# Rounding in the feed-forward part: integer conversions replaced by adding and subtracting a large constant

### Which function is being tuned?

```python
def act_quant(x):                       # per row, qb = 128
    scale = qb / clip(max(abs(x), -1), EPS)
    return clip(round(x * scale), -qb, qb - 1) / scale
def weight_quant(w):
    scale = 1.0 / clip(mean(abs(w)), EPS)
    return clip(round(w * scale), -1.0, 1.0) / scale
def bitlinear(x, w):   return einsum('bsh,oh->bso', act_quant(x), weight_quant(w))
def h_bitlinear(x, w): return einsum('bsh,oh->bso', act_quant(fwht(x)), weight_quant(w))
...
x = x + attn(layernorm(x))
h = layernorm(x)                                       # 256 x 512
inter = silu(bitlinear(h, w_gate)) * bitlinear(h, w_up)    # 256 x 2048
x = x + h_bitlinear(inter, w_down)
```

### Which lines change?

All integer tiles of the feed-forward part become f32 or bf16. Where a value was scaled and converted to an integer, it is now scaled and MAGIC (12582912.0) is added in f32; a clip and the subtraction of MAGIC follow. A block of w_gate or w_up takes three VectorE passes, not two, and they are spread over the steps i = 4 to 15. The sums and the mean of w_down come later in the head loop, its scaling by ScalarE comes after the loop, and its two VectorE passes for each block are placed before the second residual, between the gated products, and between the row maxima. ScalarE does the multiply-add for the second half of the second row tile of `y_sb`.

```diff
-        xi = at(rest + 11776, [QT, D], I16)
+        xi = at(rest + 11776, [QT, D], BF16)
-        ti = at(o_tail + 16384, [QT, I], I16)
+        ti = at(o_tail + 16384, [QT, I], BF16)
+        magic = small([1])
-        MEAN_AT = (0, 4, 12)
+        MEAN_AT = (0, 6, 14)
...
-                sp.wait_ge(tern, 2 * (KC if k < 3 else KC + 2))
+                sp.wait_ge(tern, 3 * (KC if k < 3 else KC + 2))
...
-            pe.wait_ge(tern, 16)
+            pe.wait_ge(tern, 24)
...
             def ternary(i):
-                c, step = i // 2, i % 2
+                c, step = i // 3, i % 3
...
                 if step == 0:
-                    dve.tensor_scalar(w.bitcast(I32), w, winv[:, a:a + 1], None, ALU.mult).then_inc(tern, 1)
+                    dve.tensor_scalar(w, w, winv[:, a:a + 1], MAGIC, ALU.mult, ALU.add).then_inc(tern, 1)
+                elif step == 1:
+                    dve.tensor_scalar(w, w, MAGIC + 1.0, MAGIC - 1.0, ALU.min, ALU.max).then_inc(tern, 1)
                 else:
-                    dve.tensor_scalar((wgb, wub)[a][k], w.bitcast(I32), 1.0, -1.0, ALU.min, ALU.max).then_inc(tern, 1)
+                    dve.tensor_scalar((wgb, wub)[a][k], w, -MAGIC, None, ALU.add).then_inc(tern, 1)
...
-            def round_down(k):
-                dve.wait_ge(wdch, k + 1)
-                dve.wait_ge(tern, 16)
-                dve.tensor_scalar(wdb[k], wd32[k].bitcast(I32), 1.0, -1.0, ALU.min, ALU.max).then_inc(wdv, 1)
...
-                return i - 4 if 4 <= i < 12 else None
+                return i - 4 if 4 <= i < 16 else None
...
-                if i >= NH + 1:
-                    round_down(i - NH - 1)
...
-            def to_units(dst, src, t):
-                return dve.tensor_scalar(dst, src, ascale[:, t:t + 1], 127.0, ALU.mult, ALU.min)
+            def to_units(src, t):
+                return dve.tensor_scalar(src, src, ascale[:, t:t + 1], MAGIC, ALU.mult, ALU.add)
+            def clip(dst, src):
+                return dve.tensor_scalar(dst, src, MAGIC + 127.0, -MAGIC, ALU.min, ALU.add)
...
+            def clip_down(k):
+                dve.wait_ge(wdch, k + 1)
+                dve.tensor_scalar(wd32[k], wd32[k], MAGIC + 1.0, MAGIC - 1.0, ALU.min, ALU.max).then_inc(wdclip, 1)
+            def round_down(k):
+                dve.wait_ge(wdclip, k + 1)
+                dve.wait_ge(tern, 24)
+                dve.tensor_scalar(wdb[k], wd32[k], -MAGIC, None, ALU.add).then_inc(wdv, 1)
+            clip_down(0)
+            round_down(0)
             for t in range(QT):
                 link(residual2(t))
...
-                to_units(xi[:, t, :], xn3[:, t, :], t).then_inc(xis, 1)
+                link(to_units(xn3[:, t, :], t))
+                clip(xi[:, t, :], xn3[:, t, :]).then_inc(xis, 1)
...
                     gated(4 * t + c)
-                    if t == 0 and c == 0:
-                        round_down(3)
+                    if t == 0 and c in (0, 2):
+                        clip_down(c // 2 + 1)
+                    elif t == 0 and c == 1:
+                        round_down(1)
...
                 for n, (lo, hi) in enumerate(zip(cuts, cuts[1:])):
+                    if (t, n) == (0, 0):
+                        clip_down(3)
+                    elif n == 1:
+                        round_down(t + 2)
                     dve.wait_ge(ye, 4 * t + hi)
...
                 scales_of(slice(t, t + 1))
+                dve.sem_inc(asc, 1)
                 for half in range(2):
                     part = slice(half * I // 2, (half + 1) * I // 2)
-                    to_units(ti[:, t, part], y_sb[:, t, part], t).then_inc(tis, 1)
+                    if half and t:
+                        dve.wait_ge(yun, 1)
+                    else:
+                        link(dve.tensor_scalar(y_sb[:, t, part], y_sb[:, t, part], ascale[:, t:t + 1], MAGIC,
+                                               ALU.mult, ALU.add))
+                    clip(ti[:, t, part], y_sb[:, t, part]).then_inc(tis, 1)
...
             def scale_down(k):
                 act.wait_ge(wdsc, 1)
-                act.activation(wd32[k].bitcast(I32), wd32[k], ACT.Copy, scale=winv[:, 2:3]).then_inc(wdch, 1)
+                act.activation(wd32[k], wd32[k], ACT.Identity, scale=winv[:, 2:3], bias=magic[:, 0:1]).then_inc(wdch, 1)
-                elif 11 <= i < 15:
-                    k = i - 11
+                elif 12 <= i < 16:
+                    k = i - 12
                     act.wait_ge(ld_d[k], 16)
                     abs_sum(wd32[k], 2 * KC + k)
-                elif i >= NH:
-                    scale_down(i - NH)
...
-            scale_down(2)
+            scale_down(0)
+            scale_down(1)
             act.activation(exp_table[:, :], id32[:, 0:1], ACT.Sqrt)
             std_row(0)
-            scale_down(3)
+            scale_down(2)
             store_xiT(0)
...
                 if n == 1:
                     store_xiT(1)
+                elif n == 0:
+                    scale_down(3)
...
             for t in range(QT):
+                if t:
+                    act.wait_ge(asc, t + 1)
+                    act.activation(y_sb[:, t, I // 2:], y_sb[:, t, I // 2:], ACT.Identity, scale=ascale[:, t:t + 1],
+                                   bias=magic[:, 0:1]).then_inc(yun, 1)
```

More of the change, by code:

```diff
@@ L278, in build @@
             "xi_done", "xi_turned", "xi_stored", "gate_up_psum", "silu_done", "gated"))
-        wdsc, wdch, tern = (sem(n) for n in (
-            "down_scale", "down_scaled", "ternary_steps"))
+        wdclip, wdsc, wdch, tern = (sem(n) for n in (
+            "down_clipped", "down_scale", "down_scaled", "ternary_steps"))
         bfd = sem("butterfly_steps")
@@ L283, in build @@
         wdv = sem("down_rounded")
+        asc, yun = sem("row_scales"), sem("y_in_units_by_act")
         ut, ue, hp, ye, tis, tit, tie, dn, fin, st_out = (sem(n) for n in (
@@ L892, in turn_xi @@
                     last = pe.transpose(ps[:, 4 + 3 * t, :].bitcast(BF16)[:, k * P:(k + 1) * P],
-                                        xi[:, t, k * P:(k + 1) * P].bitcast(BF16), idb[:, :])
+                                        xi[:, t, k * P:(k + 1) * P], idb[:, :])
                 last.then_inc(xit, 1)
             turn_xi(0)
-            pe.wait_ge(tern, 16)
+            pe.wait_ge(tern, 24)
             for n in range(QT * 4):
@@ L942, in turn_ti @@
                         last = pe.transpose(ps[:, half, :].bitcast(BF16)[:, b * P:(b + 1) * P],
-                                            ti[:, t, (8 * half + b) * P:(8 * half + b + 1) * P].bitcast(BF16), idb[:, :])
+                                            ti[:, t, (8 * half + b) * P:(8 * half + b + 1) * P], idb[:, :])
                     last.then_inc(tit, 1)
@@ L1247, in _ @@
             dve.memset(ones, 1.0).then_inc(ones_s, 1)
+            dve.memset(magic[:, :], MAGIC).then_inc(ones_s, 1)
             sum_rows(1)
@@ L1286, in ternary @@
                     dve.wait_ge(tern, i)
-                if i % 8 == 0:
+                if i % 12 == 0:
                     dve.wait_ge(wgs, 4 * (a + 1))
                 if step == 0:
-                    dve.tensor_scalar(w.bitcast(I32), w, winv[:, a:a + 1], None, ALU.mult).then_inc(tern, 1)
+                    dve.tensor_scalar(w, w, winv[:, a:a + 1], MAGIC, ALU.mult, ALU.add).then_inc(tern, 1)
+                elif step == 1:
+                    dve.tensor_scalar(w, w, MAGIC + 1.0, MAGIC - 1.0, ALU.min, ALU.max).then_inc(tern, 1)
                 else:
-                    dve.tensor_scalar((wgb, wub)[a][k], w.bitcast(I32), 1.0, -1.0, ALU.min, ALU.max).then_inc(tern, 1)
+                    dve.tensor_scalar((wgb, wub)[a][k], w, -MAGIC, None, ALU.add).then_inc(tern, 1)
             def mean_of(a, total):
@@ L1401, in _ @@
             dve.tensor_copy(tiT[:, 8:16, P:2 * P],
-                            ps[:, 1, :].bitcast(I16).rearrange("p (a b) -> p a b", a=8)).then_inc(tid, 1)
+                            ps[:, 1, :].bitcast(BF16).rearrange("p (a b) -> p a b", a=8)).then_inc(tid, 1)
             for t in range(QT):
@@ L1611, in _ @@
                     abs_sum(wg32[:, k, :], k)
-            def scale_down(k):
-                act.wait_ge(wdsc, 1)
-                act.activation(wd32[k].bitcast(I32), wd32[k], ACT.Copy, scale=winv[:, 2:3]).then_inc(wdch, 1)
             for i in range(NH + 2):
@@ L1634, in _, with scale_down @@
                     abs_sum(wu32[:, i - 3, :], KC + i - 3)
-                elif 11 <= i < 15:
-                    k = i - 11
+                elif 12 <= i < 16:
+                    k = i - 12
                     act.wait_ge(ld_d[k], 16)
                     abs_sum(wd32[k], 2 * KC + k)
-                elif i >= NH:
-                    scale_down(i - NH)
+            def scale_down(k):
+                act.wait_ge(wdsc, 1)
+                act.activation(wd32[k], wd32[k], ACT.Identity, scale=winv[:, 2:3], bias=magic[:, 0:1]).then_inc(wdch, 1)
+            act.wait_ge(ones_s, 2)
             def std_row(t):
```

(9 more changed lines are left out.)

### Where does the old version spend its time?

One profiled execution on the slowest core, in us unless ns is written; L12 is line 12 of the kernel. 1 busy time (PEld: TensorE's weight loads), 2 busy tenths in 40 slices (PEclk: granted clock), 3 DMA queues, 4 the chain that ended last, 5 costly groups with the idle time before them and its releaser, 6 DMA issues. The chain is left out here.

```text
span 578.2 us, 10630 instructions
## 1 busy us (share of the span) xinstructions
PE 531.2 (92%) x4286; PEld 333.2 (58%) x4286; DVE 442.0 (76%) x840; ACT 363.2 (63%) x430; POOL 28.4 (5%) x28
## 2 busy tenths in 40 slices
PE   3999999999899999999998788699999899996997
PEld 2444555553566566665665555488885555562484
DVE  2599999966899989998999798501394788648893
ACT  5624646464699979988998797510254663775442
POOL 0300000000300110020004200000000000000000
PEclk9999999999999999999998798889999999997999
DMA  8723400042445535552556459802956407000000
GB/s 317 270 74 85 133 1 1 0 127 85 137 146 161 169 110 174 168 169 110 167 164 234 157 177 400 351 1 59 279 244 268 183 1 291 1 0 0 2 2 36
DMA packets 20145, 78.84 MB, mean 136 GB/s; under 512 B 2176, under 2 KB 3200, under 8 KB 16896
## 3 DMA queue, kind: packets, MB, share of 16 engines
q1 hardware_dynamic: 20096, 78.16, 39.4%
HBM read 75.27 MB, written 0.79 MB: 132 GB/s over the span
## 5 line engine op out<-in xcount | busy, mean ns | idle before, releaser
L1120 DVE CUSTOM_DVE_ANT_0 arena<-ps,arena 128x1024 f32<-128x1024 f32 x128 | 152.6, 1220 | 15.9 <-issue 7.8
L1504 ACT ACTIVATE arena<-arena,small 128x4096 int16<-128x4096 f32 x32 | 121.5, 3798 | 2.5 <-DVE small L1133 2.4
L598 PE MATMUL ps<-arena 128*128 128x512 f16 x384 | 100.1, 380 | 0.0
L639 PE MATMUL ps<-small,arena 128*128 128x128 bf16 x1024 | 80.6, 223 | 8.1 <-DVE arena L1140 4.8
L564 PE MATMUL ps<-arena 128*128 128x512 f16 x384 | 85.2, 379 | 1.2 <-DVE arena L1051 1.2
L639 PEld LDWEIGHTS ps<-small,arena 128*128 128x128 bf16 x1024 | 60.2, 99 | 17.5 <-issue 6.7
L1511 ACT ACTIVATE arena<-ps 128x512 int32<-128x512 int32 x96 | 56.9, 593 | 20.9 <-PE ps L639 20.4
L813 PE MATMUL ps<-arena 128*128 128x256 f32 (+1 forms) x288 | 67.4, 397 | 0.7 <-ACT arena L1593 0.7
L813 PEld LDWEIGHTS ps<-arena 128*128 128x128 f32 x288 | 55.7, 194 | 11.9 <-issue 3.3
L564 PEld LDWEIGHTS ps<-arena 128*128 128x128 f16 x384 | 37.2, 98 | 43.6 <-issue 1.5
L655 PEld LDWEIGHTS ps<-arena 128*128 128x128 f16 x1024 | 43.0, 97 | 30.1 <-issue 8.2
(11 more groups left out here) (166 smaller groups left out, 711.1 us busy)
## 6 DMA issues: line engine op xcount, KB each, us to landing
arena<-key_scales SPq DMA_DIRECT2D x64, 512.0 KB, 5.8
arena<-in_ctxT SPq DMA_DIRECT2D x8, 1024.0 KB, 6.0
arena<-in_wg SPq DMA_DIRECT2D x4, 1024.0 KB, 8.4
arena<-in_wo SPq DMA_DIRECT2D x2, 2048.0 KB, 11.9
arena<-in_wu SPq DMA_DIRECT2D x4, 1024.0 KB, 6.8
arena<-in_wd SPq DMA_DIRECT2D x4, 1024.0 KB, 5.9
arena<-in_wuq SPq DMA_DIRECT2D x1, 3072.0 KB, 23.2
arena<-in_wkr SPq DMA_DIRECT2D x1, 2048.0 KB, 12.0
```

The costliest lines, as they stand in the source:

```text
L598: last = pe.matmul(ps[:, bank, :], wv16[wpart][:, k, g * P:(g + 1) * P], ctx16[cpart][:, k, tok], start=(k == 0 and i == 0), stop=(k == KC ...
L639: last = pe.transpose(ps[:, bank, :].bitcast(BF16)[:, b * P:(b + 1) * P], p16[u % 2][:, (8 * q + b) * P:(8 * q + b + 1) * P].bitcast(BF16) ...
L1120: dve.tensor_tensor_reduce(sc[:, u % 2, i * SCW:(i + 1) * SCW], ps[:, 2 * (n % 2):2 * (n % 2) + 2, :].rearrange("p a b -> p (a b)"), skb[: ...
L1504: act.activation(p16[u % 2], sc[:, u % 2, :], ACT.Exp, bias=ebias[:, u % 2:u % 2 + 1], scale=sq[:, i:i + 1], accum_out=rsum[:, u:u + 1]).t ...
```

### How long did it take before?

| what | value |
|---|---|
| median of 3 runs | 578.82 us (578.64 to 579.99) |
| profiled execution, its span | 579.99 us, 578.2 us |
| TensorE matmul busy | 531.2 us (92%) |
| VectorE busy | 442.0 us (76%) |
| ScalarE busy | 363.2 us (63%) |
| mean granted TensorE clock | 0.976 |
| VectorE clip of one w_down block (L1301) | 1218 ns |
| ScalarE scaling of one w_down block (L1614) | 1991 ns |
| VectorE scaling and rounding of 1024 columns (L1349) | 750 ns |
| attention ends, first matmul of gate and up | about 521 us, 529.1 us |

### What happened to the run time?

Run time went up by 0.56%.

The changed kernel took 582.05 us (median of 4 runs, 580.91 to 582.91), the kernel before 578.86 us beside it (4 runs, 578.64 to 579.99). The ratio is 1.0056, with a 95% interval of 1.0037 to 1.0077: 3.2 us slower, between 2.1 and 4.5 us.

The account below looks back on a forecast made before the run. TensorE was taken to set the pace in attention, with VectorE's added work lengthening the end. Terms of 0.5 + 0.6 + 2.5 = 3.6 us took 578.8 to about 582.4 us, range 580.4 to 584.4.

Parts of the forecast that it names:

- The head loop: Inside attention, TensorE sets the pace and VectorE idles: eight more weight passes of about 1.28 us should cost nothing.
- The gap before the second residual: Last attention copy to second residual: two VectorE passes (2.35 us) become a clip and a round (about 2.4 us); unchanged.
- Rounding the first row tile: First 512-wide row tile: rounding of 0.50 us on the chain becomes two dependent operations, +0.5 us.
- The gated products: First row tile: two further 1.2 us passes and a ScalarE scaling of about 2 us start the first butterfly 0.6 us later.
- The tail: After the butterflies: new VectorE work and an extra pass delay TensorE's turning of the second tile, about +2.4 to 2.6 us.
- The surplus: After the butterflies, before the last maximum: 5.1 us of new VectorE work against 2.7 us of idle time leaves 2.4 us.
- The extra pass before the second tile can be turned: First half of the second row tile: 0.7 us more, some 0.2 us of it slack, a further part hidden by ScalarE.
- The sum: Whole kernel: 0.5 + 0.6 + 2.5 = 3.6 us more, so 578.8 becomes about 582.4 us.
- The strongest way to the other side: Passes without integer types run well below 1.2 us, gaps hold them, about 579.5 us; within 0.3% was given 0.10.

Follow-up runs that it names:

- the experiment: Changed kernel with the last three w_down passes of VectorE cut to 8 columns and two w_down blocks zeroed by GpSimd; 583.69 us, ratio 1.0081 to the kernel before.

### Why was the prediction right?

The change made the kernel slower, 582.05 us against 578.86 us; 582.4 us was forecast. The main cause is VectorE's idle time in the tail, overdrawn: after the last butterfly step the kernel before left VectorE 2.67 us idle (0.76 + 0.87 + 1.04 us), and the change put three w_down passes and two multiply-adds there. TensorE then stood idle for 2.19 us before it could turn the last row tile, and the stretch from the last store of y to the last residual add grew from 9.65 to 12.17 us. With the three w_down passes dropped and all else of VectorE's work as changed it was 10.17 us (TensorE then used two of the four w_down blocks twice). That the total came out within 0.4 us is in part luck, since misses of single terms cancelled; they are named below.

- **The head loop.** Forecast: eight more passes of 1.28 us cost nothing where TensorE sets the pace. With those passes alone the kernel took 579.19 us against 579.65 us for the kernel before, and the head loop 75.88 against 75.69 us. That is 0.19 us for 9.7 us of work, where the forecast had nothing.
- **The gap before the second residual.** Forecast: unchanged, since two VectorE passes stand in it before and after. It grew by 0.13 us, from 2.61 to 2.74 us: the round now depends on the clip, and the two start 1.25 us apart. The number nearly held, but the reading behind it, that the two passes alone make the gap, did not. With w_down back in int32 and only one pass there it was still 2.58 us, and the residual waited 1.02 us for TensorE's last output projection. In the kernel before, the chain shows the later of two things that end within a few hundredths of a microsecond of each other, and taking that one away frees next to nothing.
- **Rounding the first row tile.** Forecast +0.5 us for two dependent operations; measured +0.44 us from the second residual to the first SiLU, and back at 9.63 us, the value of before, with the rows as int16.
- **The gated products.** Forecast +0.6 us; measured +0.39 us from the first SiLU to the first butterfly step. The timelines show both things that were named: VectorE's passes fill the idle times, and ScalarE's added scaling (2.08 us) holds the second SiLU back by 0.5 us. The term was sized 0.2 us too large. No run took this work away by itself, so how the 0.39 us divide between the two is not shown.
- **The tail.** Forecast +2.4 to 2.6 us; measured +2.52 us. Dropping the three w_down passes took 2.0 us of it away, and the 0.5 us that stayed are the second tile's longer rounding. The pieces were sized less well than their sum. The surplus was put at 2.4 us (5.1 us of work against 2.7 us of idle time), and the last row maximum came 2.15 us later. The extra pass before the second tile can be turned was put at 0.7 us with 0.2 us of slack; the first half took 0.84 us longer from the last maximum on, and TensorE had 0.70 us of slack there, so 0.2 us of it was seen. Another 0.17 us were lost behind that. So 2.15 + 0.20 + 0.17 = 2.52 us.
- **The sum.** By landmarks 3.66 us from the first scores on, with 3.6 us forecast. The head loop and the gap, put at nothing, brought 0.31 us; the first tile's rounding and the gated products brought 0.27 us less than their terms. The measured medians differ by 3.2 us, and by 3.7 us on a second occasion. The strongest way to the other side, passes without integers that run well below 1.2 us, did not occur: they took 1216 to 1280 ns, like the integer ones.

What the forecast did not say is that the costs of the tail don't add. Putting the rows back to int16 gave 2.34 us of the tail back, putting w_down back to int32 gave 1.99 us, though both together had cost 2.52 us. Either part alone nearly fits; only the sum overflows. The two multiply-adds (1.5 us) fit into 2.67 us of idle time, and the last maximum then waited 1.04 us for ScalarE's store as before. The three w_down passes (3.4 us back to back) don't quite: with the rows as int16 the last maximum came 0.58 us later than before. But TensorE's 0.70 us of slack took up most of that, and 0.18 us reached the last residual add.

### What carries over to other kernels?

Treat an engine's idle time in a stage as a budget: add up its idle times there, ahead of the point where another engine waits for it, and charge new work against the sum. Only the surplus can reach the end, and from it comes off what slack the waiting engine has there (0.70 us for TensorE in this tail). The same pass of 1.2 us cost 0.02 us in the head loop and about 0.7 us in the tail, so here the place of a pass mattered more than the number of passes. Before counting on removing something from the chain, look at what else ends just there: the gap before the second residual had a TensorE projection right behind the two passes.

### What did the runs show of the hardware?

Two GpSimd memsets of 128 x 2048 bf16 tiles (3.69 us together) held VectorE up for their whole length. A pair of 256-wide f32 scalings, the first begun 0.04 us behind the first memset, took 3.79 us and not 0.62 us. One scaling took 1.90 us beside a memset of 1.80 us, the other 1.97 us beside a memset of 1.95 us. The head loop grew by 2.67 us, more than the 2.0 us that the experiment freed in the tail; with the same passes dropped and no memset it took 75.86 us, as in the changed kernel. The Trainium skill, "SBUF — State Buffer", section "Who interferes with whom", says that GpSimd and a VectorE operation in a two-port mode exclude each other for a whole instruction, and that the one issued first wins. The trace agrees: each scaling ended within 0.2 us of the memset that it ran beside. In this kernel the idle GpSimd was no free place for work beside VectorE's f32 passes.

ScalarE's scaling of a 2048-wide block took 1991 ns with a scale read per row and no bias, and 2.08 us with a bias read per row as well. The function went from Copy to Identity and the output from int32 to f32 at the same time, so the runs do not show which of these the 0.09 us belong to.
